# A third residual buffer laid over a weight buffer, and that buffer's next weights moved behind two down tiles

**Profile.** The page is one execution under the profiler, slowest core; times in us unless marked ns, Lnnn a source line. Parts: engine busy times, 40 slices in busy tenths (PEclk is TensorE's granted clock), DMA queues, the critical chain, the costliest instruction groups (busy, mean ns, idle before and its releaser), DMA issues.

```text
span 1765.0 us, 19682 instructions; the slowest of 8 cores (1752.8 to 1765.0 us)
## 1 busy us (share of the span) xinstructions
PE 1651.8 (94%) x7648; PEld 750.4 (43%) x7648; DVE 505.9 (29%) x686; ACT 287.4 (16%) x454; POOL 98.4 (6%) x156
## 2 busy tenths in 40 slices
PE   5586997899999999999999999999999999999976
PEld 3133433344444444444444444444444444444432
DVE  3777775301310130122103201311130022102225
ACT  1467632500010000000000000000000000000314
POOL 2030130000000000000000000000000000000000
PEclk9687998899999999999999999999999999999998
DMA  9936685554353325425443533454325424643675
GB/s 151 193 90 154 137 138 117 124 98 84 57 96 72 72 48 105 85 49 90 78 80 61 100 72 72 72 90 78 72 48 101 84 56 99 116 75 63 104 189 215
DMA packets 24186, 171.32 MB, mean 97 GB/s; under 512 B 4448, under 2 KB 4576, under 8 KB 7328
## 3 DMA queue, kind: packets, MB, share of 16 engines
q0 software_dynamic: 17632, 135.01, 43.5%
q1 hardware_dynamic: 6464, 35.05, 5.7%
HBM read 288.28 MB, written 16.78 MB: 173 GB/s over the span
## 4 chain that ended last, share of the span: by engine, by line
PE 87%; DVE 4%; DMA 3%; issue 3%; ACT 2%; POOL 0%; DVEq 0%; ACTq 0%; SPq 0%; POOLq 0%
PE big L549 54%; PE big L570 27%; PE big L495 1%; DMA out<-s_x2eA 1%; DMA s_xtB<-xtok 1%; PE big L407 1%; DVE s_xs L1193 1%; PE big L399 1%; PE big L418 1%; PE big L473 1%; DMA s_o<-ones 1%; PE big L484 0%; DVE s_dBu L1184 0%; ACT s_z4T L854 0%; DMA s_x2eA<-x_stash 0%
## 5 line engine op out<-in xcount | busy, mean ns | idle before, releaser
L549 PE MATMUL big<-s_z4T,s_gubuf 128*128 128x512 bf16 x4608 | 1008.5, 381 | 5.0 <-ACT s_z4T L854 5.0
L549 PEld LDWEIGHTS big<-s_z4T,s_gubuf 128*128 128x128 bf16 x4608 | 451.4, 98 | 555.7 <-issue 20.6
L570 PE MATMUL big<-s_wdbuf,s_h 128*128 128x512 bf16 x2304 | 506.5, 382 | 9.2 <-DVE s_h L1275 9.2
L570 PEld LDWEIGHTS big<-s_wdbuf,s_h 128*128 128x128 bf16 x2304 | 227.1, 99 | 287.9 <-issue 20.6
L1275 DVE TENSOR_TENSOR s_h<-big,s_gs 128x512 bf16<-128x512 f32 x136 | 94.0, 691 | 823.7 <-PE big L549 800.1
L1056 ACT ACTIVATE s_gs<-big 128x512 bf16<-128x512 f32 x133 | 79.3, 597 | 1192.1 <-PE big L549 1192.0
L1300 DVE TENSOR_TENSOR s_facc<-big,s_facc 128x1024 f32<-128x1024 f32 x96 | 117.6, 1225 | 217.6 <-PE big L570 217.6
L1559 POOL DMA_DIRECT2D s_gubuf<-Wgu x80 | 42.6, 533 | 957.4 <-PE big L549 957.4
L1193 DVE TENSOR_TENSOR_SCAN s_xs<-s_dA,s_state,s_dBu 128x512 f32<-128x512 f32 x36 | 47.6, 1321 | 8.1 <-DVE s_dBu L1184 7.2
L813 ACT ACTIVATE s_dA<-big,s_A 128x512 f32<-128x512 f32 x48 | 32.9, 685 | 45.4 <-PE big L473 30.0
L1562 POOL DMA_DIRECT2D s_wdbuf<-Wdn x20 | 10.8, 538 | 502.4 <-PE big L570 479.4
(11 more groups left out here) (190 smaller groups left out, 527.3 us busy)
## 6 DMA issues: line engine op xcount, KB each, us to landing
s_gubuf<-Wgu POOLq DMA_DIRECT2D x80, 1024.0 KB, 8.9
s_wdbuf<-Wdn POOLq DMA_DIRECT2D x20, 2048.0 KB, 15.8
s_xcb<-xTc POOLq DMA_DIRECT2D x16, 512.0 KB, 20.8
x_stash<-s_mrA SPq DMA_DIRECT2D x6, 1024.0 KB, 14.3
s_xtA<-xtok SPq DMA_DIRECT2D x4, 1024.0 KB, 11.8
s_xtB<-xtok SPq DMA_DIRECT2D x4, 1024.0 KB, 7.7
s_x2eA<-x_stash SPq DMA_DIRECT2D x4, 1024.0 KB, 6.6
out<-s_x2eA SPq DMA_DIRECT2D x4, 1024.0 KB, 7.3
```

What stands on the lines that cost most here:

```text
L549: m = e.matmul(slot[q_of(n)][:, 512 * up:512 * up + 512], gubuf[L % NGR][:, 2048 * up + 128 * kk:2048 * up + 128 * kk + 128], z4T[g][:, 51 ...
L570: m = e.matmul(slot[q_of(n)][:, 512 * b:512 * b + 512], h_sb[g][:, 512 * k + 128 * (tt % 4):512 * k + 128 * (tt % 4) + 128], wdbuf[G % 2][ ...
```

**Starting point.**

| what | value |
|---|---|
| time, median of 3 runs (lowest to highest) | 1766.53 us (1763.38 to 1767.07) |
| the profiled execution, its own time | 1766.56 us |
| span of its slowest core (core 5); all cores | 1765.0 us; 1752.8 to 1765.0 us |
| TensorE busy over the span; share of the chain that ended last | 1651.8 us (94%); 87% |
| `s_xtB<-xtok` in that chain | 1% |
| TensorE busy from 282 to 345 us | 43.6 us of 63 |
| granted clock, 282 to 300, 300 to 345, 400 to 500 us | 0.81, 0.84, 1.00 |
| gate and up load (1 MB), median from issue to landing, whole run | 8.9 us |

**Reference program.**

```python
x = x + _layernorm(attn(_layernorm(x)))        # attn ends in: out = y @ out_proj_W.T ; return out + residual
z = _layernorm(x)                              # 2048 wide
shared = _mlp(z, sh_gate, sh_up, sh_down)      # hidden 8192; _mlp: (g * sigmoid(g) * u) @ dw.T
routed = _mlp(z, r_gate, r_up, r_down) * comb_w[:, None]   # hidden 1024
x = x + _layernorm(shared + routed)
```

**Change tried.** The four residual tiles of group 1 use three buffers in place of two; the third lies at the address of `gubuf[3]`. Tile 6 is loaded as soon as the eighth gate and up unit of p = 0 has freed that buffer, tile 7 goes into `xtB[0]` after `x2(4)`, as tile 6 did. The load of `gubuf[3]` with weights 11, which stood at that place, now stands behind the loads of the down tiles 2 and 3 and waits for `x2(6)`.

```diff
-    xtB = [at(f"s_xtB{i}", (128, 2048), F32, Q0 + (160 + 8 * i) * K) for i in range(2)]
+    xtB = [at(f"s_xtB{i}", (128, 2048), F32, Q0 + o * K) for i, o in enumerate((160, 168, 24))]
...
-        return xtA[tt] if tt < 4 else xtB[tt % 2]
+        return xtA[tt] if tt < 4 else xtB[(tt - 4) % 3]
...
-    d_xtA, d_xtB, d_x2s = sems("d_xtA", 4), sems("d_xtB", 2), sems("d_x2s", 2)
+    d_xtA, d_xtB, d_x2s = sems("d_xtA", 4), sems("d_xtB", 3), sems("d_x2s", 2)
...
-                    e.wait_ge(d_xtB[tt % 2], 16 * ((tt - 4) // 2 + 1))
+                    e.wait_ge(d_xtB[(tt - 4) % 3], 32 if tt == 7 else 16)
...
         for j in range(6, 11):
             c_mul(3, j)
-        e.wait_ge(p_un, 8)
-        load_gu(11)
         c_mul(3, 11)
         e.wait_ge(p_un, last_dn(0, 0) + 1)
         load_wd(2)
         e.wait_ge(p_un, last_dn(0, 1) + 1)
         load_wd(3)
+        e.wait_ge(v_x2, 7)
+        load_gu(11)
...
         e.dma_start(out=xtB[1][:], in_=xtok[5]).then_inc(d_xtB[1], 16)
+        e.wait_ge(p_un, 8)
+        e.dma_start(out=xtB[2][:], in_=xtok[6]).then_inc(d_xtB[2], 16)
         for tt in range(4, 8):
             e.wait_ge(v_x2, tt + 1)
-            if tt < 6:
-                e.dma_start(out=xtB[tt % 2][:], in_=xtok[tt + 2]).then_inc(d_xtB[tt % 2], 16)
+            if tt == 4:
+                e.dma_start(out=xtB[0][:], in_=xtok[7]).then_inc(d_xtB[0], 16)
             e.dma_start(out=x2_st[tt], in_=mrB[tt - 4][:]).then_inc(d_x2s[tt % 2], 16)
```

**Outcome.** Run time went down by 0.69%.

The changed kernel takes 1753.6 us (median; 1750.86 to 1754.24) against 1766.53 us (1763.38 to 1767.07) for the kernel before, measured beside it. The ratio is 0.9931, 95% interval 0.9917 to 0.9944: by it the change saves 12.2 us, between 9.9 and 14.7 (the two medians lie 12.9 us apart). The forecast was 1753.5 us.

A forecast was written before the change was run, and what follows sets the result against it. The chain through VectorE, ScalarE and two residual loads was taken to bound the stretch before the second group's first unit. Tile 7 starting 13.9 us earlier, less perhaps 1 us, gave 13 us less: 1753.5 us, between 1748 and 1760.

The forecast's parts named there:

- Tile 6's wait of 10.5 us: VectorE's idle time before tile 6, needed at 286.8 us; asked for at about 256.7 us, the wait of 10.5 us goes.
- Tile 7 was to be wanted at 296.5 us and to land at 297.1: VectorE's next residual tile, asked for at 282.85 us, lands after 14.25 us; its first half starts 13.9 us earlier.
- The 31.2 us from tile 7 to the first unit: Stretch from tile 7's first half to the second group's first gate and up unit, claimed to stay at 31.2 us.
- TensorE's order: TensorE's order of work between tile 7's first half and the second group's first unit, perhaps taking back 1 us.
- the sum of 13 us: Total saving forecast: tile 7's first half 13.9 us earlier, with perhaps 1 us taken back by TensorE's order.
- The moved weights: Weights issued at about 303 us behind a down tile, landing by 325 us; first user, the sixth unit, at 342 us.
- The slower outcome: Moved weights, sharing transfer engines with stores, land some 35 us later; sixth unit stands 18 us, time 1771 us; slower 0.04.

**Why the prediction was right.**

The main cause, shown: with two buffers, VectorE stood idle for 10.5 us before tile 6 and 4.2 us before tile 7 of the second group, because each tile could be asked for only when an earlier one was done with its buffer, and that idle time lay on the chain to the second group's first gate and up unit. The third buffer lets tile 6 be asked for 31 us earlier and tile 7 one step, 20 us, earlier; of 14.6 us of waiting 2.0 are left on the slowest core, and that unit starts 12.4 us earlier. The kernel keeps this to the end: from that unit on the cores take 1421.0 us on the mean, 1421.2 before, and the time is 1753.6 us after 1766.5, ratio 0.9931 (0.9917 to 0.9944).

- **Tile 6's wait of 10.5 us was to go.** It went whole: VectorE's first step on tile 6, which adds the residual, runs at 287.06 us right behind the work before it. The tile had been asked for at 251.8 us and not, as forecast, at 256.7, where the weights had been issued: the old place of the weights' issue was late because GpSimd had its own work before it, while SyncE waits for nothing but the freed buffer. With tile 6 again asked for only after tile 4's second residual add, as before, all else as changed, VectorE waited 11.0 us and the kernel took 1763.1 us (0.9983 of the time before).
- **Tile 7 was to be wanted at 296.5 us and to land at 297.1, so that 0.6 us of waiting stay.** It was wanted at 296.7 and landed at 298.6, 2.0 us of waiting. The landing took 15.3 us, not the 14.25 of tile 6's load, whose place it took. With tile 7 again asked for one step later, VectorE waited 4.3 us for it and the kernel took 1758.6 us (0.9965).
- **The 31.2 us from tile 7 to the first unit were to stay, and TensorE's order was perhaps to take back 1 us.** They stayed, 31.24 us (298.71 to 329.95); TensorE took back nothing. The two small misses, 1.4 us too little waiting and 1 us too much for TensorE, nearly cancel, and that is luck; so the sum of 13 us met 12.4 in the traces and 12.2 in time.
- **The moved weights were to land by 325 us, some 17 us before their first user.** They were issued at 304.96, landed at 326.9, some 19 us before their first user, and TensorE ran through its first 92 matmuls of the second group without a gap. The slower outcome, weights that come some 35 us later, did not come near. With the weights moved alone and two buffers the kernel took 1765.88 us (1.0001 of the time before): the move costs nothing and gives nothing that the interval (0.9986 to 1.0015) shows.
- **TensorE's clock,** which the prediction did not name: between 282 and 300 us it was granted 1.00 in place of 0.81, and one might put the gain down to it. With 42 spare matmuls in TensorE's idle time, in the kernel before, the clock there was 1.00 too and the time 1766.4 us (0.9998, 0.9983 to 1.0013). In this stretch, whose length VectorE, ScalarE and the loads set, the higher clock was worth nothing that the runs show, 3.0 us at the most.

**What to carry to other kernels.**

When a wait for a load stands in the chain, ask two times of the new order, not one: when the buffer can be asked for, and when the tile is wanted once the wait before it is gone. Here the second tile was wanted 10 us earlier (296.7 in place of 307.0 us) as soon as the first came in time, so a third buffer that served the first tile alone gave 8.8 of the 12.3 us by which the way from tile 4's first step to the second group's first unit got shorter (mean of the eight cores; 1758.6 us, 0.9965); for the rest the second tile's request had to move too. A buffer of a later stage that lies idle for one step is room for such a tile if its next load has slack, and the slack is read from that load's landing and its first user (here some 19 us).

**What the runs showed of the hardware.**

- The time of a load of one size varied with what else was under way. A 1 MB residual tile landed 5.9 us after its request when asked for at 251.8 us; the transfer engines were 0.73 busy in that time and moved 1.3 MB in all. Asked for at 283.2 us in the same execution, the next one took 15.3 us, with a down tile (issued at 277.3, landed 19.6 us later) and stores under way; the engines were 0.96 busy and moved 3.0 MB, so two thirds of it was other traffic. Asked for one step later, at 293.6 us in the kernel with that one change, it landed within 8.1 us, at 301.7; the down tile issued before it had only 2.4 us to go, and the next was issued 1.4 us after it. Ten microseconds earlier in the request were three in the landing. The Trainium skill, on the page "DMA: Bandwidth & Descriptors", section "Issuing engines are not separate DMA queues", says that transfers started by different engines run on the same 16 DMA engines and interleave; the trace agrees, by the 5.9 and 15.3 us. That the down tile alone makes the difference was not tried.
- The eight cores come to this stretch at different times, tile 4's first half between 261.3 and 271.2 us in the six profiles, other cores early in each execution. The ends of two cores are compared from there; between the slowest cores of the two profiles it was 269.8 and 270.2 us.
- TensorE, 3.4 us idle before it, was granted 0.64 on the mean over the first 6.55 us of the second group in the changed kernel, a mix of its two levels of 1.2 and 2.4 GHz, and the 20 matmuls recorded there took all of it (at 1.00, from 305.38 us, 32 took 7.07):

```profile
329.95:336.50 6.55, 6.55 (x20) 2.48 (x21) 0.00 (x0) 0.45 (x1) 0.00 (x0) 0.64 0.01 3
```
